# Router, gate transposes, squares and input preparation placed at other expert tiles in a two-layer Flamingo kernel

## The edit

It is a change of places only; the instructions of the network stay the same, apart from two more instructions where a block of one form is now in two.

- VectorE: the router of half 1 has seven parts. Parts 1 and 2 stand at tiles 0 and 1, the normalised rows of half 2 at tiles 2 and 3 in two pieces, router parts 3 to 7 at tiles 4 to 6. In half 2 the seven parts stand one, two, two and two at tiles 31 to 34. Ahead of the loop wr_sb is written before residual1(1), and both normalise_input stand behind stats1(1). residual1 and stats1 of chunk 2 move from tile 20 to 19, ffn_scales from tile 18 to 26, several gated and add_y by one tile.
- TensorE: gates_transposed goes from tile 6 to tile 8, behind scores(2); scores(3) from tile 9 to 10; the transposes and attend of chunk 2 come one tile earlier. Ahead of the loop prep_values stands before the input transposes.
- ScalarE: high1(0) and high2(0) stand before squares(0); the input's high parts behind all prep_evac of the A products; squares of chunks 2 and 3 at tiles 17 and 19, right behind the tile's relu and ahead of place_b1 and high2; gates_evac at tile 9; the exponentials exps1 over tiles 44 to 50.
- GpSimd: low1(0) before inv_rms(0); the root of chunk 2 before low2 of expert 6, that of chunk 3 before low1 of expert 7.

The core of the diff:

```diff
@@ GpSimd
             fold_rows(0)
+            low1(0)
             inv_rms(0)
-            low1(0)
...
+                if e == 7:
+                    inv_root(7, 6, 8)
                 low1(e)
                 if e == 6:
                     inv_rms(3)
-                if e == 7:
                     inv_root(6, 4, 6)
                 low2(e)
-                if e == 7:
-                    inv_root(7, 6, 8)
@@ ScalarE
             place_b1(0)
+            high1(0)
+            high2(0)
             squares(0)
             wt_evac(1)
-            high1(0)
             squares(1)
...
+                if n in (17, 19):
+                    squares(2 + (n - 17) // 2)
                 if n in (0, 5, 8, 12, 15, 18, 21):
...
-                if n == 7:
+                if n == 9:
                     gates_evac(0)
...
-                if n in (15, 17):
-                    wt_evac(2 + (n - 15) // 2)
-                if n in (18, 19):
-                    squares(n - 16)
+                if n in (14, 17):
+                    wt_evac(2 + (n - 14) // 3)
...
-                if 44 <= n <= 46:
-                    exps1(0, (0, 5, 10)[n - 44], (5, 10, 16)[n - 44])
-                if 47 <= n <= 49:
-                    exps1(1, (0, 5, 10)[n - 47], (5, 10, 16)[n - 47])
+                if 44 <= n <= 47:
+                    exps1(0, (0, 5, 10, 14)[n - 44], (5, 10, 14, 16)[n - 44])
+                if 47 <= n <= 50:
+                    exps1(1, (0, 3, 7, 11)[n - 47], (3, 7, 11, 16)[n - 47])
@@ TensorE
             prep_pair(N_A + 2)
+            prep_values(N_VT)
             keep_running(1, 2)
             input_transposes(0)
-            prep_values(N_VT)
-            keep_running(3, 2)
+            keep_running(1, 2)
             input_transposes(1)
...
                 if n == 6:
-                    eng.wait_ge(s["pevac_a"], on_act(N_VT2 - 1))
-                    gates_transposed(0)
                     eng.wait_ge(s["lgsub_ready"], 1)
                     first_transposes("xnb_ready", 1, 3, HTILE, NTILE)
                 if n == 8:
-                    eng.wait_ge(s["xt_evac"], 2)
-                if n == 9:
+                    eng.wait_ge(s["pevac_a"], on_act(N_VT2 - 1))
+                    scores(2)
+                    gates_transposed(0)
+                if n == 10:
                     eng.wait_ge(s["gt_evac"], 1)
-                if n in (8, 9):
-                    scores(n - 6)
+                    scores(3)
...
-                if n in (14, 16):
-                    weights_transposed(2 + (n - 14) // 2)
-                if n in (17, 18):
-                    attend(n - 15)
+                if n in (13, 16):
+                    weights_transposed(2 + (n - 13) // 3)
+                if n in (16, 18):
+                    attend(2 + (n - 16) // 2)
@@ VectorE
             residual1(0)
             stats1(0)
-            residual1(1)
-            normalise_input(0)
-            stats1(1)
-            low_input(0)
-            normalise_input(1)
             eng.wait_ge(s["wr0_loaded"], 16)
             after(step(eng.tensor_tensor(wr_sb[:], wr_in, wr0[:], ALU.subtract)))
             eng.tensor_copy(wr_sb[0:1, :], br_bc[0:1, :]).then_inc(s["wr_ready"], 1)
+            residual1(1)
+            stats1(1)
+            normalise_input(0)
+            normalise_input(1)
+            low_input(0)
             low_input(1)
...
-                if n in (1, 2, 3):
-                    router(0, n + 1)
+                if n == 1:
+                    router(0, 2)
+                if n == 2:
+                    normalise(5, 4, 6)
+                if n == 3:
+                    normalise(5, 6, 8).then_inc(s["xnb_ready"], 1)
                 if n == 4:
-                    normalise(5, 4, 8).then_inc(s["xnb_ready"], 1)
...
+                    router(0, 3)
+                    router(0, 4)
+                if n == 5:
+                    router(0, 5)
+                    router(0, 6)
+                if n == 6:
+                    router(0, 7)
...
-                if n == 18:
+                if n == 26:
                     ffn_scales()
```

More of the change, by code:

```diff
@@ L654, in _ @@
                     high_input(2 + (n - 25) // 4)
[L655 to L656 removed]
+                if n in (26, 30):
+                    input_copy(2 + (n - 26) // 4)
                 if n == 29:
@@ L1190, in router @@
                     eng.wait_ge(s["pool_const"], 2)
+                if part == 3:
                     after(step(eng.tensor_tensor(dif[:], pk, pe_, ALU.subtract)))
-                if part == 3:
+                if part == 4:
                     after(step(eng.tensor_tensor(dif[:], dif[:], tie[:].unsqueeze(1).broadcast_to([P, HTILE, E, E]),
                                                  ALU.is_gt)))
+                if part == 5:
                     after(step(eng.tensor_tensor(dif[:], dif[:], pk, ALU.mult)))
-                if part == 4:
+                if part == 6:
                     after(step(eng.tensor_reduce(cum[:], dif[:], AX, ALU.add)))
+                if part == 7:
                     after(step(eng.tensor_tensor(lone[:], cum[:], pr[:], ALU.is_le)))
@@ L1300, in _ @@
                     router(0, 1)
-                if n in (1, 2, 3):
-                    router(0, n + 1)
-                if n == 4:
-                    normalise(5, 4, 8).then_inc(s["xnb_ready"], 1)
-                if n in (8, 9):
-                    row_max(n - 6)
-                if n == 18:
-                    ffn_scales()
-                if n in (12, 14):
-                    gated((n - 12) // 2)
-                if n in (11, 13):
-                    weights(2 + (n - 11) // 2)
-                if n == 15:
-                    add_y(1)
@@ L1315, in _ @@
-                if n in (20, 21):
-                    residual1(n - 18)
-                    stats1(n - 18)
-                if n in (16, 19, 23, 27, 31, 35):
-                    gated((16, 19, 23, 27, 31, 35).index(n) + 2)
-                if n in (17, 20, 24, 28, 32, 35):
-                    add_y((17, 20, 24, 28, 32, 35).index(n) + 2)
-                if n in (22, 23):
-                    normalise_input(n - 20)
-                if n in (26, 29):
-                    low_input(2 + (n - 26) // 3)
@@ L1326, in _ @@
-                if n in (31, 32, 33, 34):
-                    router(1, n - 30)
+                if n == 1:
[4 more added lines that the diff above has]
+                    normalise(5, 6, 8).then_inc(s["xnb_ready"], 1)
+                if n == 4:
+                    router(0, 3)
[3 more added lines that the diff above has]
+                    router(0, 6)
@@ new lines, in _ @@
+                if n == 6:
+                    router(0, 7)
+                if n in (8, 10):
+                    row_max(2 + (n - 8) // 2)
+                if n == 26:
+                    ffn_scales()
+                if n in (13, 15):
+                    gated((n - 13) // 2)
+                if n in (11, 14):
+                    weights(2 + (n - 11) // 3)
+                if n == 16:
+                    add_y(1)
+                if n in (19, 21):
+                    residual1(2 + (n - 19) // 2)
+                    stats1(2 + (n - 19) // 2)
@@ new lines, in _ @@
+                if n in (17, 20, 24, 27, 31, 35):
+                    gated((17, 20, 24, 27, 31, 35).index(n) + 2)
+                if n in (18, 22, 25, 28, 32, 35):
+                    add_y((18, 22, 25, 28, 32, 35).index(n) + 2)
+                if n in (21, 23):
+                    normalise_input(2 + (n - 21) // 2)
+                if n in (25, 29):
+                    low_input(2 + (n - 25) // 4)
+                if n == 31:
+                    router(1, 1)
+                if n == 32:
+                    router(1, 2)
+                    router(1, 3)
@@ L1328, in _ @@
+                if n == 33:
+                    router(1, 4)
+                    router(1, 5)
+                if n == 34:
+                    router(1, 6)
+                    router(1, 7)
                 if n == 37:
```

7 lines of the change are left out of this document (2 added, 5 removed).

## What the kernel has to compute

```python
x = x + tanh(g_xattn[0]) * L0_xattn(layernorm(x), ctx, ctx)      # differential attention, RMS norm
x = x + tanh(g_ffn[0])   * L0_ffn(layernorm(x))                  # 8 experts, top-p router
x = x + tanh(g_xattn[1]) * L1_xattn(layernorm(x), ctx, mask)     # 16 heads
x = x + tanh(g_ffn[1])   * L1_ffn(layernorm(x))                  # quantised SiLU

def L0_ffn(x, Wr, br, W1, b1, W2, b2):
    probs = softmax(x @ Wr + br)                                 # 8 experts
    keep = (cumsum of the sorted probs < 0.8), the largest always
    gate = probs * keep
    h = relu(einsum('bth,ehf->betf', x, W1) + b1)                # 128 -> 512
    y = einsum('betf,efh->beth', h, W2) + b2                     # 512 -> 128
    return einsum('bte,beth->bth', gate, y)
```

## Baseline

| what | value |
|---|---|
| runs | 190.26, 188.07, 190.00 us; median 190.0 us |
| profiled execution | 191.15 us, of which its span is 189.4 us |
| TensorE matmuls busy | 165.8 us (88% of the span) |
| VectorE busy | 136.1 us (72%) |
| ScalarE busy | 101.0 us (53%) |
| GpSimd busy | 59.1 us (31%) |
| mean granted TensorE clock | 0.949 of full speed |

### Its profile

The page is one execution under the profiler, slowest core; times in us unless marked ns, Lnnn a source line. Parts: engine busy times, 40 slices in busy tenths (PEclk is TensorE's granted clock), DMA queues, the critical chain, the costliest instruction groups (busy, mean ns, idle before and its releaser), DMA issues.

```text
span 189.4 us, 2729 instructions
## 1 busy us (share of the span) xinstructions
PE 165.8 (88%) x893; PEld 134.1 (71%) x894; DVE 136.1 (72%) x322; ACT 101.0 (53%) x283; POOL 59.1 (31%) x72
## 2 busy tenths in 40 slices
PE   6969889559998995699999999999999989688861
PEld 5758778248886854477887887777888869566860
DVE  1575779964498786946497868885975477759894
ACT  2384776518786546346676466998435320057040
POOL 3124479522557497910000134020060211100010
PEclk9999999978999999799999999999999999759985
DMA  5689136442847640100000420201201000000003
GB/s 158 182 282 355 43 112 207 139 165 55 196 138 166 208 132 0 36 23 0 2 2 7 163 58 3 53 22 37 57 20 35 0 3 2 0 0 3 0 0 111
DMA packets 8408, 15.04 MB, mean 79 GB/s; under 512 B 1559, under 2 KB 3767, under 8 KB 8138
## 3 DMA queue, kind: packets, MB, share of 16 engines
q1 hardware_dynamic: 7962, 14.64, 25.4%
q10 hardware_dynamic: 432, 0.23, 0.4%
HBM read 14.29 MB, written 0.57 MB: 78 GB/s over the span
## 4 chain that ended last, share of the span: by engine, by line
PE 41%; DVE 22%; ACT 14%; DMA 8%; POOL 6%; issue 5%; SPq 2%; DVEq 0%; ACTq 0%
PE ps L713 36%; ACT PR L567 6%; DMA l1w<-in_l1w 5%; PE ps L710 5%; DVE hlo L1296 3%; DMA raw<-in_experts 3%; ACT hhi L627 3%; DVE xn L1119 2%; DVE l1w L1410 2%; POOL w1lo L374 2%; DVE hmx L1404 2%; POOL raw L370 2%; POOL w2lo L379 2%; ACT SC L470 1%; DVE kvo L1439 1%
## 5 line engine op out<-in xcount | busy, mean ns | idle before, releaser
L1296 DVE SCALAR_TENSOR_TENSOR hlo<-ps,hhi 128x512 fp32r<-128x512 f32 x64 | 43.8, 687 | 31.5 <-ACT hhi L627 31.2
L627 ACT ACTIVATE hhi<-ps 128x512 fp32r<-128x512 f32 x64 | 37.8, 598 | 41.7 <-PE ps L713 41.4
L713 PE MATMUL ps<-xhi,w1hi 128*128 128x512 f32 x64 | 31.1, 486 | 1.7 <-DVE hlo L1296 1.2
L713 PE MATMUL ps<-hhi,w2hi 128*128 128x512 f32 x64 | 25.7, 402 | 0.5 <-DVE hlo L1296 0.5
L713 PE MATMUL ps<-hlo,w2hi 128*128 128x512 f32 x64 | 25.8, 403 | 0.0
L713 PE MATMUL ps<-hhi,w2lo 128*128 128x512 f32 x64 | 25.7, 401 | 0.0
L713 PE MATMUL ps<-xhi,w1lo 128*128 128x512 f32 x64 | 25.7, 401 | 0.0
L713 PE MATMUL ps<-xlo,w1hi 128*128 128x512 f32 x64 | 25.6, 401 | 0.0
L358 POOL TENSOR_TENSOR rstd<-ve,mhalf 128x2 f32<-128x2 f32 (+1 forms) x12 | 8.8, 733 | 52.3 <-DVE ve L1114 52.3
L713 PE MATMUL ps<-ident 128*128 128x64 f32 x138 | 19.2, 296 | 2.3 <-POOL ident L384 1.7
L713 PEld LDWEIGHTS ps<-ident 128*128 128x128 f32 x138 | 18.8, 214 | 3.1 <-POOL ident L384 1.7
(11 more groups left out here) (183 smaller groups left out, 297.2 us busy)
## 6 DMA issues: line engine op xcount, KB each, us to landing
raw<-in_experts SPq DMA_DIRECT2D x8, 512.0 KB, 5.6
G<-gates_dram SPq DMA_DIRECT2D x16, 256.0 KB, 3.3
w1r<-in_experts SPq DMA_DIRECT2D x8, 256.0 KB, 4.3
l1w<-in_l1w SPq DMA_DIRECT2D x2, 1024.0 KB, 9.0
l1w<-in_ffnw SPq DMA_DIRECT2D x1, 560.0 KB, 3.5
early_sb<-in_early SPq DMA_DIRECT2D x1, 333.0 KB, 3.2
xs<-in_x SPq DMA_DIRECT2D x2, 128.0 KB, 2.6
out<-xs SPq DMA_DIRECT2D x2, 128.0 KB, 1.8
```

Of the source, the lines that this page charges most:

```text
L627: eng.activation(hhi[:, n % 4, :], ps[:, UPB[n % 3], :], ACT.Relu).then_inc(s["hi_ready"], 1)
L713: return eng.matmul(dst, lhsT, rhs, start=start, stop=stop)
L1296: eng.scalar_tensor_tensor(hlo[:, n % 4, :], ps[:, UPB[n % 3], :], 0.0, hhi[:, n % 4, :].bitcast(F32), ALU.max, ALU.subtract).then_inc(s[" ...
```

## Timing with the edit

Change in run time: -5.4%.

The changed kernel takes 179.41 us (median of 4 runs, 179.17 to 179.74), the kernel before 189.43 us in the same series of runs: a ratio of 0.9462 [0.9418, 0.9506]. The forecast was 180.2 us. All medians here leave out the slow executions, those over 1.5% above the fastest of their kernel: one of the changed kernel run again (183.88 us), one with the exponentials over six tiles (182.18) and two of the kernel before (192.72 each).

The account below looks back on a forecast made before the run. TensorE was taken to bound the kernel, standing still in two holes waiting mainly on VectorE. Gains 1.1 + 4.15 + 0 + 4.35 + 0.2 = 9.8 us off the 190.0 us median gave 180.2 us, range 176.5 to 185.0.

Parts of the forecast that it names:

- the first hole: TensorE's stall at 35 to 40 us, waiting on VectorE for hlo 0.99, gates 0.49 and xn 2.67 us.
- Head: Up to tile 0: unheld wr_sb copy (some 0.4 us) and earlier second-chunk rows (0.6 to 0.7) gain 1.1 us.
- The removed 5.85 us: Tiles 0 to 9: 4.15 us of TensorE waits and 1.7 us of low clock after them would go.
- the new waits: Tiles 0 to 9: TensorE would wait 1.05 us for hlo at tile 8 and 0.65 for the gates, 1.7 together.
- The gates and the queue behind them: ScalarE's evacuation and store, G loads and expert 5's load, queued behind the gates: costed at nothing, otherwise paid at attend(3).
- Tiles 19 to 26: Squares and roots ahead of the weight split: 5.8 us removed, 1.45 of new waits, net gain 4.35 us.
- the 1.6 us put to the second hole: Low clock charged to TensorE's 1.96 and 2.27 us waits for x1 and half 2's normalised input; expected back with them.
- Rest: After tile 26: exponentials over seven tiles instead of six remove TensorE's 0.20 us wait, gain 0.2 us.
- Nothing held (A, 177.4): Rival: GpSimd's instructions fall between VectorE's, so none is held; gain 12.65, 177.4 us, chance 0.18.
- VectorE stays the bound (B, 184.5): Rival: five router steps in parts 3 to 7 each held 1.2 us; 4.3 us of gain lost, 184.5 us, chance 0.15.
- The second hole moved (C, 183.8): Rival: expert 7's fold 2 us later, clock falls again (1.6); ScalarE idle over 4 us; 183.8 us, chance 0.11.
- A clock that stays low (D): Rival: more, shorter TensorE waits keep the clock at 1.2 GHz; 196.2 us at 14 such tiles, chance 0.04.

Follow-up runs that it names:

- the quiet kernel: Constant fills replacing GpSimd's splits of experts 1, 2 and folds of 2, 3: on the kernel before 182.24 us; in the short-wait paragraph, on the changed kernel, 178.36 us.
- the two quiet kernels: The kernel before (182.24 us) and the changed kernel (178.36 us), each with GpSimd's splits of experts 1, 2 and folds of 2, 3 as constant fills.
- The run with the load first: The changed kernel with expert 5's load put ahead of the wait for stored gates and the three G loads on SP's queue: 178.8 us.

## Looking back

### Why the prediction was right

The mechanism held, stage by stage. That the time came within 0.8 us is in part luck: the traces gained 11.4 us where the sum had 9.8, and most of the difference went because the kernel before was slower when it was profiled than in the median of its series.

**What bounds.** That VectorE's held instructions make the first hole was argued from the earlier trace rows; the quiet kernel shows it.

**Head.** Forecast 1.1, in the trace 0.87. The copy fell to 0.19 us as costed. The mis-sized term is the second chunk's rows: 0.6 to 0.7 us earlier by the forecast, 0.55 in the rows (its normalisation starts at 22.84 before and 22.29 after). The split of expert 0 ahead of the root, for which the sum had no term, cost the first matmul next to nothing. By the rule of the Trainium skill, "SBUF — State Buffer", section "Who interferes with whom", a copy in the two-port mode and a GpSimd instruction exclude each other for the whole instruction, and the copy would have been held behind the power instruction; it ran inside one (19.74 to 19.93 us, beside 19.71 to 20.40). For the 1.3 us subtractions the trace agrees with the rule (1.26 us in the head as before).

**Tiles 0 to 9.** The removed 5.85 us went whole: waits and clock. The mis-sized term is the new waits: 1.7 us were forecast, 0.39 stand in the rows, and by the starts they cost 0.8 (0.37 before tile 8; 0.45 before the gates, which start 0.87 us behind the group ahead of them, where the like group at 42.44 takes 0.42). The sign "waits of about a microsecond" was not met. That 5.85 - 0.39 = 5.46 comes so near the 5.43 measured is partly luck, since rows make the waits of both kernels too small: against the two quiet kernels 6.1 us were there and 1.0 is left. The waits came where they were put, before tile 8 on hlo and before the gates. The holds add up as counted, 3.1 us by the forecast and 3.25 in the rows against unheld lengths: the division 0.91, a normalisation pair 0.99 (0.4 forecast, and a tile earlier), one comparison step 0.98, the product 0.37. What was too pessimistic is how far behind that leaves VectorE: hlo of tile 5 came at 36.19 (35.50 + 0.69), not 36.5, TensorE wanted it some 0.5 us later than I had it, and the gates followed.

**The gates and the queue behind them, costed at nothing.** This was wrong in kind and small in size. GpSimd waited 1.00 us for expert 5's raw rows, ScalarE 2.39 for the fold behind it, and TensorE 0.40 at attend(3): the cover that the sum named was gone, and the price was the one named for it, a stage of -0.26. The run with the load first shows that queue to be the cause of GpSimd's wait, which is gone there. That TensorE's 0.40 hangs on it alone is not shown, since TensorE was itself late in that run.

**Tiles 19 to 26.** Forecast 4.35, measured 4.91. Of the three new waits 1.45 us were forecast and 0.69 came (0.20, 0.49, none). What the sum got wrong is whose the clock was: the 1.6 us put to the second hole also come back when only the first hole goes, with waits of 2.26 us still there. The forecast held since both went. It may also be why the parts do not add up: undone one by one they cost 4.9 + 3.6 + 1.5 = 10.0 us and 0.5 for the exponentials, where the whole gained 11.9 in that series; the missing 1.4 us is about this clock.

**Rest.** Forecast 0.2, measured 0.45. The cause was right and its size taken from a row: undoing the exponentials alone brings back a row of 0.21 us and 0.48 us of time.

**Rivals.** Nothing held (A, 177.4): the holds are there. VectorE stays the bound (B, 184.5) asked for five held steps in parts 3 to 7; two came (1.40 and 0.79 us), and TensorE had slack for nearly all of them. The second hole moved (C, 183.8): ScalarE's wait for expert 7's fold was 3.54 us, under the 4 named as the sign. A clock that stays low (D): 1.00 through both stages.

### What to carry to other kernels

A two-engine hold is worth what its reader lacks in slack: before reordering, give the held engine quiet neighbours once (constant fills) to see what all holds together cost, then lay them where the fastest engine has work ahead. A stage's lost clock is not safely that stage's own, so undo parts one at a time before adding gains. An earlier consumer pulls its loads forward on a shared queue; ask which load then lands last.

### What was not expected of the hardware

**The clock.** After waits of 1.45 and 2.26 us (tiles 11 to 30 undone) and of 1.28 and 2.26 us (GpSimd quiet) the granted clock stayed at 1.00, that is 2.4 GHz; after 1.96 and 2.27 us in the kernel before it was 0.78 and 0.87. The waits were shorter by 0.5 to 0.7 us in all, and there was no first hole some 35 us ahead of them in the quiet run, nor in the other. Which of the two decides was not tried and stays open.

**A short wait costs more than its row says.** The row at 36.34 us shows 0.20, but the start before it is at 35.74, 0.60 earlier, where the pace is 0.23: 0.37 us lost. Since a matmul's row (0.40 us) is longer than the distance of two starts, the idle time in a row leaves out a part of a wait, here nearly half. That is why 0.39 us of waits in rows were worth about 1.0 us in the quiet kernel (some 0.2 of it in waits too short for a row), and a row of 0.21 us 0.48 at the exponentials.

**Who is held.** Beside GpSimd's subtractions a product, comparison or scaling of VectorE on SBUF took 1.1 to 1.6 us; hlo, which reads PSUM, took its usual 0.69 at 35.50 us in the middle of a split. Holding seems to go the other way too: the longest of GpSimd's subtractions (1.47, 1.48, 1.73 and 1.74 us at 35.15, 36.58, 55.26 and 68.21) each start while VectorE is in a comparison step, a product or a sum of two tiles in SBUF. An hlo is not the reason: the split at 27.20 us has one inside it (27.64) and took 1.28.
